# In the states-only stage the second group's injections move from ScalarE and TensorE to VectorE, with a new placement of the work around the steps

**Profiler page.** The page is one execution under the profiler, slowest core; times in us unless marked ns, Lnnn a source line. Parts: engine busy times, 40 slices in busy tenths (PEclk is TensorE's granted clock), DMA queues, the critical chain, the costliest instruction groups (busy, mean ns, idle before and its releaser), DMA issues. The chain is left out here.

```text
span 1122.2 us, 17224 instructions; the slowest of 8 cores (1117.3 to 1122.2 us)
## 1 busy us (share of the span) xinstructions
PE 993.2 (89%) x6333; PEld 799.2 (71%) x6333; DVE 836.4 (75%) x932; ACT 826.9 (74%) x1604; POOL 554.4 (49%) x191
## 2 busy tenths in 40 slices
PE   5879989998999999998999899994978679889997
PEld 2467668866887688757886679764865258788886
DVE  3788599777988598859977698859755289985414
ACT  5868886788867986888768887685999997831532
POOL 1075457754666377643875477543821017890000
PEclk9889899998999899999999899987998689999999
DMA  5700147003520236002700435012553172086000
GB/s 175 190 1 1 4 77 231 2 4 39 160 67 1 27 109 195 1 4 39 225 2 1 53 123 154 2 4 38 186 201 102 22 181 83 8 248 188 1 1 21
DMA packets 68053, 88.82 MB, mean 79 GB/s; under 512 B 48448, under 2 KB 54848, under 8 KB 61312
## 3 DMA queue, kind: packets, MB, share of 16 engines
q1 hardware_dynamic: 64304, 76.15, 26.8%
q0 software_dynamic: 3664, 11.53, 3.5%
HBM read 84.54 MB, written 3.26 MB: 78 GB/s over the span
## 5 line engine op out<-in xcount | busy, mean ns | idle before, releaser
L1447 POOL TENSOR_TENSOR hx<-hx,c_all 128x2048 f32<-128x2048 f32 x84 | 382.0, 4548 | 101.5 <-DVE hx L1314 97.2
L761 PEld LDWEIGHTS bank<-diag_b,dtuT 128*128 128x128 f32 x2048 | 256.9, 204 | 37.0 <-issue 34.6
L761 PE MATMUL bank<-diag_b,dtuT 128*128 128x128 f32 x2048 | 265.6, 289 | 14.9 <-DVE hx L1314 14.5
L1314 DVE TENSOR_TENSOR_SCAN hx<-hx,hlast,bank 128x512 f32<-128x512 f32 x192 | 230.2, 1260 | 48.9 <-PE bank L761 39.9
L1434 POOL TENSOR_TENSOR hx<-dtu,b_all 128x2048 f32<-128x2048 f32 x31 | 141.2, 4556 | 253.4 <-DVE hx L1342 102.2
L730 PE MATMUL bank<-ident,hx 128*128 128x128 f32 x1792 | 221.0, 278 | 9.5 <-POOL hx L1447 9.5
L730 PEld LDWEIGHTS bank<-ident,hx 128*128 128x128 f32 x1792 | 205.5, 143 | 24.7 <-POOL hx L1447 13.0
L1081 ACT ACTIVATE hx<-dt,aneg 128x512 f32<-128x512 f32 x336 | 213.3, 710 | 0.1
L1314 DVE TENSOR_TENSOR_SCAN hx<-hx,bank 128x512 f32<-128x512 f32 x144 | 164.5, 1201 | 48.9 <-PE bank L761 37.2
L1029 ACT ACTIVATE scaled<-dtuT,b_columns 128x128 f32<-128x128 f32 x512 | 152.9, 390 | 0.3
L1081 ACT ACTIVATE bank<-dt,aneg 128x512 f32<-128x512 f32 x112 | 74.4, 684 | 28.3 <-DVE hx L1314 28.2
(11 more groups left out here) (149 smaller groups left out, 1263.3 us busy)
## 6 DMA issues: line engine op xcount, KB each, us to landing
c_all<-bc_rows SPq DMA_DIRECT2D x28, 1024.0 KB, 11.3
diag_b<-diag_rows SPq DMA_DIRECT2D x14, 1024.0 KB, 6.9
b_all<-bc_rows SPq DMA_DIRECT2D x8, 1024.0 KB, 17.8
c_all<-h_dram SPq DMA_DIRECT2D x8, 1024.0 KB, 7.2
h_True<-h_dram POOLq DMA_DIRECT2D x2, 4096.0 KB, 21.7
win<-w_in_dram SPq DMA_DIRECT2D x4, 1024.0 KB, 12.3
c_all<-w_dram SPq DMA_DIRECT2D x3, 1024.0 KB, 10.5
w_True<-w_dram POOLq DMA_DIRECT2D x3, 1024.0 KB, 14.7
```

Of the source, the lines that this page charges most:

```text
L761: i = pe.matmul(to, dtuT[:, t, c * P:(c + 1) * P], diag_b[DIAG_GROUPS.index(g)][:, n * NT + t, :], start=True, stop=True)
L1314: dve.tensor_tensor_scan(buf[:, n, :], buf[:, n, :], slot[n][:], start, ALU.mult, ALU.add).then_inc(scan_done, 1)
L1447: pool.tensor_tensor(buffer(u, k)[:], buffer(u, k)[:], c_all[g][:], ALU.mult).then_inc(hc_pool, 1)
```

**Starting point.**

| | before |
|---|---|
| time, median of 3 (lowest to highest) | 1123.62 us (1122.59 to 1124.4) |
| time of the profiled execution | 1123.95 us |
| its span on the slowest core | 1122.2 us |
| spans of the 8 cores | 1117.3 to 1122.2 us |
| PE (matmul) busy | 993.2 us, 89% |
| PEld (weight load) busy | 799.2 us, 71% |
| DVE (VectorE) busy | 836.4 us, 75% |
| ACT (ScalarE) busy | 826.9 us, 74% |
| POOL (GpSimd) busy | 554.4 us, 49% |
| granted TensorE clock, share of full speed | 0.942 to 0.950 |

**Task.**

```python
def mamba_mixer(x, ipw, cw, cb, xpw, dtw, dtb, A_log, Dp, opw):
    xi, z = split(einsum("bld,ed->ble", x, ipw))
    u = silu(causal_conv4(xi, cw) + cb)
    dt_in, Bm, C = split(einsum("ble,re->blr", u, xpw))       # 16, 16 and 16 rows
    dt = softplus(einsum("blr,er->ble", dt_in, dtw) + dtb)
    A = -exp(A_log)
    def step(h, inp):                                         # over 1024 tokens
        h = exp(dt_t[..., None] * A) * h + (dt_t * u_t)[..., None] * B_t[:, None, :]
        return h, einsum("ben,bn->be", h, C_t)
    y = (scan(step) + u * Dp) * silu(z)
    return einsum("ble,de->bld", y, opw)
# x: [4, 1024, 256], 512 inner channels, 16 states, fp32
x = x + layernorm(four_mamba_layers(layernorm(x)))            # each: rmsnorm, mixer, residual
x = x + layernorm(ffn(layernorm(x)))                          # 256 -> 1024 -> 1024 -> 1024 -> 256, ternary weights
```

**Patch.** In stage 6, the four steps of group 1 get their injections from VectorE: one product of dtu and B over 128x2048, into the step's buffer, just ahead of its recurrences. B is spread over the partitions by a new 1 MB transfer into the tile `scaled`, which held ScalarE's scaled columns. ScalarE's 64 scalings of that stage, TensorE's 64 transposes of them and the load of the B columns are left out, and the decays of these steps go to the PSUM banks, as those of group 0 do. ScalarE's four products u * D for stage 6 (the skip), which no sum used, are left out too. In every stage TensorE's convolutions, x projection and output projection can be placed in two halves each. Some places in the tables of every stage are new; the matmuls that only keep TensorE at work (`WARM_AT`) go from 51 to 41 in each stage that has a next one, and from 9 to 8 in the last, and the row of transposes that is sent ahead of the FFN (`WARM_END`) goes from 116 to 100.

```diff
-    "full": {"norm": 4.25, "x0": 4.75, "x1": 5.5, "x2": 5.5, "x3": 6.25, "conv0": 7.25, "conv1": 7.5, "xdb": 8.25,
-             "dt0": 9, "dt1": 9, "dt2": 9, "dt3": 9, "z0": 11.75, "dtT0": 12.25, "z1": 12.75, "z2": 15.25, "z3": 16,
-             "dtT1": 17, "dtT2": 21.25, "dtT3": 25.5},
...
+    "full": {"norm": 4.25, "x0": 4.75, "x1": 5.5, "x2": 5.5, "x3": 6.25, "conv0a": 7.25, "conv0b": 7.25,
+             "conv1a": 7.5, "conv1b": 7.5, "xdba": 8.25, "xdbb": 8.25, "dt0": 9, "dt1": 9, "dt2": 9, "dt3": 9,
+             "z0": 11.75, "dtT0": 12.25, "z1": 12.75, "z2": 15.25, "z3": 16, "dtT1": 17, "dtT2": 20.5, "dtT3": 25.5},
...
-    "states": {"squares": 3, "normalise": 3, "hnT": 3.5, "x0": 4.5, "x1": 4.75, "x2": 6.75, "x3": 7, "conv0": 7.25,
-               "conv1": 7.75, "silu": 8.75, "xdb": 8.75, "dt0": 9.75, "dt1": 9.75, "dt2": 9.75, "dt3": 9.75,
-               "exp0": 9.75, "exp1": 10, "ln0": 11, "ln1": 11, "skip0": 12, "skip1": 12, "dtT0": 12.25,
-               "skip2": 12.75, "skip3": 12.75, "dtT1": 12.75, "dtT2": 22.75, "dtT3": 26.5},
+    "states": {"squares": 3, "normalise": 3, "hnT": 3.5, "x0": 4.75, "x1": 4.75, "x2": 6.75, "x3": 7, "conv0": 7.25,
+               "conv1": 7.75, "silu": 8, "xdb": 8, "dt0": 9.75, "dt1": 9.75, "dt2": 9.75, "dt3": 9.75, "exp0": 9.75,
+               "exp1": 10, "ln0": 11, "ln1": 11, "dtT0": 12, "dtT1": 12.75, "dtT2": 22.75, "dtT3": 26.5},
...
 WARM_AT = {
-    "full": {0.75: 6, 2.25: 3, 3: 8, 3.25: 2, 3.5: 6, 9.5: 8, 12.25: 6, 14: 6, 14.75: 6},
-    "last": {0.75: 2, 10.75: 3, 12: 4}}
-
-ROOT_BEHIND = {"full": 4, "states": 3, "last": 6}
+    "full": {2.25: 3, 3: 8, 3.25: 2, 3.5: 6, 9.75: 2, 10.75: 3, 11.25: 3, 12.25: 6, 12.75: 8},
+    "last": {2.5: 8}}
+
+ROOT_BEHIND = {"full": 4, "states": 3, "last": 7}
 
 SUM_BEHIND = {0: 1, 1: 1.75, 2: 1.75, 3: 1.25}
 
-
-
-WARM_END = 116
+INJECT_AT = {0: 0, 1: 0, 2: 0.25, 3: 0.25}
+
+
+
+WARM_END = 100
...
+def by_vector(u, k):
+
+    return u == STATE_ONLY and k % NG == SCALED_GROUP
+
+
+def in_buffer(u, k):
+
+    return by_pool(k) or by_vector(u, k)
...
+            def load_spread():
+
+                v, g = STATE_ONLY, SCALED_GROUP
+                await_pe_injection(sp, v - 1, STEPS - NG + g)
+                sp.dma_start(b_spread, bc_rows[v % 2][g * GROUP:(g + 1) * GROUP, :].rearrange("(a n) t -> a n t", a=1)
+                             .to_broadcast([P, GROUP, TOK])).then_inc(spread_loaded, 16)
...
-            def x_projection(v):
-                pe.wait_ge(wx_loaded, 16 * (v // HALVES + 1))
-                to = take_bank("xdb", v, 0)
-                for c in range(EC):
+            def x_projection(v, chunks=range(EC)):
+                if chunks[0] == 0:
+                    pe.wait_ge(wx_loaded, 16 * (v // HALVES + 1))
+                    to = take_bank("xdb", v, 0)
+                else:
+                    to = work_bank("xdb", v, 0)
+                for c in chunks:
...
-                pe.wait_ge(skip_made, EC * u + c + 1)
+                pe.wait_ge(skip_made, EC * outputs(u) + c + 1)
...
             def stage(u):
                 for k in range(STEPS):
-                    sums(u, k)
-                    around(u, k)
-                    if not by_pool(k + 1):
-                        inject(u, k + 1, (0, 1))
-                    sums(u, k + 0.25)
-                    around(u, k + 0.25)
-                    if not by_pool(k + 1):
-                        inject(u, k + 1, (2, 3))
-                    sums(u, k + 0.5)
-                    around(u, k + 0.5)
-                    sums(u, k + 0.75)
-                    around(u, k + 0.75)
+                    for at in (0, 0.25, 0.5, 0.75):
+                        sums(u, k + at)
+                        around(u, k + at)
+                        if not in_buffer(u, k + 1):
+                            inject(u, k + 1, [n for n in range(GROUP) if INJECT_AT[n] == at])
...
-                act.wait_ge(columns_loaded, 16 * (v + 1))
-                if EC * v + c > 0:
+                act.wait_ge(columns_loaded, 16 * (outputs(v) + 1))
+                if v == STATE_ONLY + 1 and c == 0:
+                    act.wait_ge(vector_inject_made, EC)
+                elif EC * v + c > 0:
...
-                    to = slot[n][:] if by_pool(k) else buffer(u, k)[:, n, :]
+                    to = slot[n][:] if in_buffer(u, k) else buffer(u, k)[:, n, :]
...
-                        if by_pool(k + 1):
+                        if in_buffer(*divmod(step(u, k + 1), STEPS)):
                             decays_ahead(u, k + 1, (n,))
-                    if not by_pool(k + 2):
+                    if not in_buffer(*divmod(step(u, k + 2), STEPS)):
                         decays_ahead(u, k + 2, range(GROUP))
                     ahead = step(u, k + AHEAD)
-                    if chunk_group(ahead)[1] == SCALED_GROUP and ahead < STEPS * STAGES:
+                    if chunk_group(ahead)[1] == SCALED_GROUP and ahead < STEPS * STAGES and not in_buffer(*divmod(ahead, STEPS)):
                         scale_by_b(ahead // STEPS, ahead % STEPS // NG)
...
+            def inject_spread(u, k):
+                c = chunk_group(k)[0]
+                await_buffer(dve, u, k)
+                dve.wait_ge(dtu_made, EC * u + c + 1)
+                dve.wait_ge(spread_loaded, 16)
+                dve.tensor_tensor(buffer(u, k)[:], dtu[u % 2][:, c:c + 1, :].to_broadcast([P, GROUP, TOK]), b_spread,
+                                  ALU.mult).then_inc(vector_inject_made, 1)
+                dve.wait_ge(vector_inject_made, c + 1)
+
             def recur(u, k, states):
                 first, buf = GROUP * step(u, k), buffer(u, k)
                 if by_pool(k):
                     await_injection(dve, u, k)
+                elif by_vector(u, k) and states[0] == 0:
+                    inject_spread(u, k)
...
-                        if not by_pool(k):
-                            dve.wait_ge(pe_inject_made, GROUP * (made_alike(u, k) - 1) + n + 1)
-                        injected = buf[:, n, :] if by_pool(k) else slot[n][:]
-                        decay = slot[n][:] if by_pool(k) else buf[:, n, :]
+                        if not in_buffer(u, k):
+                            dve.wait_ge(pe_inject_made, GROUP * (injections(u, k) - 1) + n + 1)
+                        injected = buf[:, n, :] if in_buffer(u, k) else slot[n][:]
+                        decay = slot[n][:] if in_buffer(u, k) else buf[:, n, :]
```

More of the change, by code:

```diff
@@ L97 @@
 VECTOR_AT = {
-    "full": {"convolve": 7.25, "rest0": 10.25, "rest1": 10.25, "sum0": 11.75, "sum1": 12.5, "dtu0": 12.5,
-             "dtu1": 12.5, "dtu2": 12.5, "dtu3": 12.5},
+    "full": {"convolve": 7.25, "rest0": 10.25, "rest1": 10.25, "sum0": 12, "sum1": 12.5, "dtu0": 12.5, "dtu1": 12.5,
+             "dtu2": 12.5, "dtu3": 12.5},
     "states": {"convolve": 7.25, "rest0": 11.25, "rest1": 11.25, "sum0": 12.5, "sum1": 12.5, "dtu0": 12.5,
-               "dtu1": 12.5, "dtu2": 12.5, "dtu3": 12.5},
@@ L102 @@
-    "last": {"convolve": 9.75, "rest0": 12.5, "sum0": 12.75, "rest1": 13.5, "sum1": 13.5, "dtu0": 13.5, "dtu1": 13.5,
+               "dtu1": 12.5, "dtu2": 12.5, "dtu3": 12.5, "behind0": 12.5, "behind1": 12.5, "behind2": 12.5,
+               "behind3": 12.5},
+    "last": {"convolve": 9.75, "rest0": 12.5, "sum0": 12.75, "rest1": 13.5, "sum1": 13.5, "dtu0": 13.5, "dtu1": 14,
              "exact": 15.25, "dtu2": 15.75, "dtu3": 15.75},
-    "first": {"diagonals0": 1, "diagonals1": 2, "rest1": 17.25, "sum1": 17.5, "dtu1": 17.5, "dtu2": 17.75,
+    "first": {"diagonals0": 1, "diagonals1": 1.75, "rest1": 17.25, "sum1": 17.5, "dtu1": 17.5, "dtu2": 17.75,
@@ L105 @@
               "dtu3": 18.5},
-    "output": {"gate0": 10.75, "gate1": 12.25, "gate2": 15.5, "gate3": 17, "residual0": 18.25, "residual1": 18.5},
-    "output_last": {"gate0": 8.75, "gate1": 8.75, "gate2": 14.75},
-    "output_states": {"gate0": 12.75, "gate1": 14.25, "gate2": 15.75, "gate3": 17.75, "residual0": 17.75,
+    "output": {"gate0": 10.75, "gate1": 12.25, "gate2": 15.5, "gate3": 17, "residual0": 19, "residual1": 19},
+    "output_last": {"gate0": 9, "gate1": 9.75, "gate2": 14.75},
+    "output_states": {"gate0": 13, "gate1": 14.25, "gate2": 15.75, "gate3": 17.75, "residual0": 17.75,
@@ L177, in by_pool, with injections, kind, saved_alike @@
     return k % NG == POOL_GROUP
-def made_alike(u, k):
-    return (EC if by_pool(k) else EC * (NG - 1)) * u + sum(by_pool(i) == by_pool(k) for i in range(k + 1))
+def by_vector(u, k):
+    return u == STATE_ONLY and k % NG == SCALED_GROUP
+def in_buffer(u, k):
+    return by_pool(k) or by_vector(u, k)
+def injections(u, k):
+    def kind(w, i):
+        return by_pool(i), by_vector(w, i)
+    return sum(kind(w, i) == kind(u, k) for w in range(u + 1) for i in range(STEPS if w < u else k + 1))
+def saved_alike(j, k):
+    return (EC if by_pool(k) else EC * (NG - 1)) * j + sum(by_pool(i) == by_pool(k) for i in range(k + 1))
 def product_by_pool(u, k):
@@ L313, in build @@
         RING = NG
```

(82 more changed lines are left out.)

**After the run.** The kernel now needs 0.79% less time.

| | before | after |
|---|---|---|
| time, median of 20 | 1123.24 us | 1114.41 us |
| ratio to before | | 0.9921, 95% interval 0.9900 to 0.9943 |
| time of the profiled execution | 1123.95 us | 1113.78 us |
| its span, slowest core | 1122.2 us | 1112.0 us |
| spans of the 8 cores | 1117.3 to 1122.2 us | 1106.4 to 1112.0 us |

The kernel is 0.8% faster, 8.8 us by the medians. The slowest core of the profile is now core 1. First the page of the kernel after, busy time and share of the span.

What follows compares the result with a forecast made beforehand. The prediction took ScalarE to hold stage 6, before and after the change. Stage 6 was to give 14 us and the end 1.3, about 15 us in sum, for 1109 us, between 1101 and 1117.

Steps and rivals of the forecast that it cites:

- ScalarE holds the stage: Stage 6: ScalarE is busy 114.37 of 119 us and still leads after the change, at about 95 us.
- the placing of VectorE's new products off the limit: Stage 6: four products over 128x2048 add 9.3 us to VectorE, about 71 us in all, below ScalarE's 95.
- 19.1 us come off ScalarE in that stage: Stage 6: leaving out the 64 scalings takes 19.1 us off ScalarE, down to about 95 us.
- the stage gives 14 us: Stage 6 gets 14 us shorter: ScalarE's 19.1 us less an estimated 5 us of new waits.
- 5 us do not come back: Stage 6: an estimated 5 us lost as ScalarE follows VectorE through PSUM banks in two steps, and to last-stage preparation waits.
- the rest moves nothing: Outside stage 6 and the end: moves are small, ten transposes fewer could save a little or lower the clock; counted as nothing.
- the end gives 1.3 us: End: sixteen fewer transposes would save 1.8 us, of which VectorE's y allows 1.3.
- The forecast way to a slower kernel: Full stages: clock falling from 0.93 to 0.90 adds 4 us in each of six, 24 us, time 1132 us; slower 0.07.

**Why the prediction was right in direction and range, and wrong in its parts.**

It forecast 15 us less, 1109 us, and the kernel took 1114.41 against 1123.24: faster, within the range of 1101 to 1117, with a gain of 8.8 us. The range held partly by luck, as the terms erred in both directions: the states-only stage (stage 6) gave 2.9 us where 14 were forecast, the other stages 5.0 where nothing was, and the end 1.8 where 1.3 were.

**The main cause.** ScalarE held the states-only stage: busy 113.7 of 118.4 us. Taking its scalings there away is what made that stage shorter. With the new injections alone, old places kept, the stage fell from 118.4 to 110.9 us and the kernel to 0.9964 of its time. With the scalings put back on ScalarE in the changed kernel, as work nobody uses, and TensorE's transposes still left out, the stage rose by 6.9 us and the kernel to 0.9999 of the time before: by the time the whole gain was gone. The stage was then 122.4 us, 4.0 longer than before the change, and that ate up what the other stages had won. The rest of the gain comes from the new places: run alone they shorten stages 0, 2, 3, 4 and 7 and the end by 5.9 us and lengthen the states-only stage by 3.0 (4.6 beside the new injections). Of the 9.8 us by which the median span fell, the new injections alone give 6.0 and the new places alone 3.2.

**That ScalarE holds the stage: right.** So was the placing of VectorE's new products off the limit: it is busy 70.9 of 115.8 us with them on core 1.

**That 19.1 us come off ScalarE in that stage: wrong by a quarter.** The trace before has 64 scalings in the stretch, the right number, but not the right ones. They are made three steps ahead, so 16 of the 64 belonged to the next stage and stayed (4.8 us in the trace after), and 16 of those removed lay in stage 5, whose length did not change (131.0 and 130.9 us). Stage 6 lost 48 of them, 14.4 us as measured when they were put back.

**That the stage gives 14 us, and 5 us do not come back, for the PSUM banks and for waits in the work that prepares the last stage: the size failed, and one of its two causes.** The stage gave 7.5 us with the injections alone and 2.9 in the changed kernel. ScalarE's idle time in the stage rose from 4.7 us to 12.5 with the injections alone and to 15.8 in the changed kernel. The PSUM banks are hardly in it. The waits of the kernel after, ScalarE on core 1 in that stage (us, times, longest):

```profile
ACT yg L1141 <- PE bank L776: 4.8, 1, 4.8
ACT uu L996 <- PE bank L664: 4.5, 2, 2.3
ACT yg L946 <- DVE residual L495: 1.6, 1, 1.6
ACT dt L1055 <- PE bank L722: 1.5, 2, 1.1
ACT bank L1126 <- DVE hlast L1365: 0.9, 2, 0.5
...
ACT bank L1126 <- DVE hx L1373: 0.5, 1, 0.5
```

and of the kernel before, core 5:

```profile
ACT dt L1009 <- PE bank L676: 1.5, 2, 1.1
ACT dtuT L1016 <- PE bank L743: 0.8, 2, 0.6
ACT dtu L1044 <- DVE xi L1247: 0.8, 1, 0.8
ACT yg L1093 <- PE bank L730: 0.7, 1, 0.7
```

Three waits are new or larger: for the last sums of stage 5 (4.8 us against 0.7), for its residual (1.6 against none) and for TensorE's input projection (L664, 4.5 against none). Banks: 1.4 us. ScalarE reaches work of other engines before they have finished it. How the end of each step moved, in us from the start of the stage, medians of the cores:

| step | before | injections alone | after | after, scalings put back | after, TensorE filled |
|---|---|---|---|---|---|
| 1 | 5.9 | 9.6 | 10.0 | 10.1 | 9.8 |
| 2 | 20.6 | 20.5 | 21.9 | 22.0 | 21.2 |
| 11 | 73.1 | 72.6 | 74.7 | 78.6 | 74.1 |
| 12 | 87.8 | 81.6 | 83.6 | 92.4 | 83.1 |
| 14 | 113.8 | 107.7 | 110.1 | 119.4 | 109.0 |
| 15 | 118.4 | 110.9 | 115.5 | 122.4 | 111.9 |

The 14 us that ScalarE no longer needs hardly show against the kernel before until step 12. In step 2 these kernels end within 1.5 us of each other: VectorE stands there in its queue for the residual of stage 5, until the output projection is done (7.2 us of waits in the kernel after). ScalarE's smaller queue pays first in step 12, 6.2 us with the injections alone. A first explanation of the loss was that ScalarE now makes the decays of the steps of group 1 later, one by one between its other items. It found no support: with them two steps ahead in a free tile the stage took 117.0 us, not less than 115.5. One recurrence held up for 4.3 us and 6.9 us more at half clock cloud that run.

**That the rest moves nothing: wrong by 5 us.** Stages 0, 2, 3, 4 and 7 are 1.3, 1.0, 0.7, 1.1 and 0.9 us shorter, and with the new places alone 1.3, 0.9, 0.7, 0.9 and 0.4. Which of the new places does it, and whether the ten filling matmuls left out have a part, was not tried. That the same tables cost the states-only stage 3.0 to 4.6 us was not foreseen either. About 2 us of it go with TensorE's clock: the last step took 3.2 us with the injections alone, 5.4 with the new places as well, and 2.9 again with TensorE filled. Core by core it took 2.8 to 3.0 us where none of it was at half clock, and 5.1 to 6.0 where 2.5 us or more were, in these three kernels. The rest of it is open.

**That the end gives 1.3 us: nearly right.** The end is 1.8 us shorter with the new places and unchanged without them (109.3 and 109.4 us against 111.1 and 111.0), as 16 transposes of 0.11 us come to. The forecast took 0.5 us off that, since TensorE would wait for VectorE's y; it did not have to wait for all of it: TensorE's transposes of y begin at 1022.59 us, and the last of its four pieces ends at 1023.19.

**The forecast way to a slower kernel**, a lower clock in the full stages, did not happen: the granted clock of stages 2 to 4 is 0.96 to 0.97 before and after, and that of stage 5, where the forecast had read its 0.93, 0.92 both times. In the states-only stage the clock did matter. It is granted at half, 1.2 GHz, for 30.7 to 37.5 us of it. On every core the first stretch at half that is 10 us or longer begins 24 to 28 us after the stage's start; TensorE stands idle for 10.7 us there, from 23.5 to 34.2 us on core 1. 162 transposes of no use in TensorE's idle time there brought the time at half clock from 34.1 to 13.7 us by the medians and took 3.6 us off the stage; in the kernel before they took 1.8 us off. The Trainium skill, "TensorE: Matmul & The Clock Gate", section "What's actually happening", says that "the default state is throttled, and activity releases the throttle". The traces agree: filled gaps, fewer microseconds at half clock.

So the main cause of the measured gain is settled by two runs: ScalarE's work taken away with the old places kept, and ScalarE's work alone put back. Each split by stage rests on one profiled execution of 8 cores, and which of the new places wins time in which stage stays open. What ScalarE's relief could become if the waits for stage 5's end and for TensorE were out of the way was not tried.

**What to carry to other kernels.**

Work that runs ahead of its stage has to be counted by where it runs, not by what it is for: a row's count over a stretch can have the right number of the wrong instructions. Relief of an in-order engine is worth what it does not then spend waiting for others; here 14.4 us were worth 6.9 to 7.5 (6.1 to 9.3 by the end of the last step but one, since TensorE's clock shifts the last step), and putting the same work back as dead work priced it directly. A change that bundles a move of work with new places should be run in halves: here one half won 7.5 us in a stage and the other took 4.6 of them back while winning some 6 elsewhere.

**What the runs showed of the hardware.**

GpSimd held VectorE up where VectorE read two operands from SBUF. A recurrence with its decays in SBUF took 5.05 us instead of 0.75, from 806.71 to 811.76 us, while a GpSimd product over 128x2048 ran from 806.24 to 811.21; the recurrence ended 0.55 us behind it. The first of VectorE's new products in the changed kernel shows a smaller case: it took 3.59 us against a median of 2.29, and began 1.4 us before the end of a GpSimd product. VectorE, then GpSimd, core 1:

```profile
799.78 3.59 DVE L1346 TENSOR_TENSOR hx<-dtu,scaled 128x2048 f32<-128x2048 f32 x1
```

```profile
796.69 4.53 POOL L1507 TENSOR_TENSOR hx<-hx,c_all 128x2048 f32<-128x2048 f32 x1 [0.15 <-DVE hx L1373]
```

The Trainium skill, "GPSIMD Engine Reference", section "Specifications", calls the SBUF interfaces "Shared with VectorE", with contention for VectorE instructions "with two SBUF inputs"; both rows agree. Recurrences that read one operand from PSUM took 0.75 us through the same GpSimd product in the changed kernel.

The same program also has stage 6 at different lengths on the 8 cores of one execution: with the injections alone 109.8 us on the four cores with 27.3 us at half clock, 112.0 on the two with 30.7, and 114.6 and 116.0 on the two with 34.1. As the slowest core is the metric, such a spread hides part of a gain: the median span fell by 6.0 us there, the slowest by 4.5.
